# A selective-scan block with its u and B scratch tensors laid out anew in DRAM

### What does this kernel compute?

```python
proj = x @ x_proj_w.T + x_proj_b
dt_r, Bm, C = jnp.split(proj, [D_RANK, D_RANK + N], axis=-1)
dt = jax.nn.softplus(dt_r @ dt_proj_w.T + dt_proj_b)
A = -jnp.exp(A_log)
dA = jnp.exp(jnp.einsum('bld,dn->bldn', dt, A))
dBX = (dt * x)[..., None] * Bm[:, :, None, :]
# scan along l: state[l] = dA[l] * state[l-1] + dBX[l]
attn = jnp.einsum('bln,bldn->bld', C, state)
x = layernorm(x + attn)
x = layernorm(x + x @ (ternary(w) * alpha).T + bias)
```

### What was edited?

`u_scr` becomes (half, part, l, k, tiles x channels) and `b_scr` (chunk, l, k, pairs x tiles x states), where a row of a tile is 16 k + l. The parts in SBUF are reordered to match. A half of u is stored by three DMAs of one part each, and loaded by three that each write one part to all the partitions that hold it (48, 48 and 32), with the source repeated. The blocks stand in another order in `u_stack` and `b_diag`, and `fill` addresses them so. The wait of the C load for its store moves into `c_load`. The diff is cut: the other ScalarE copies, the memsets and the two residual matmuls only change their indices.

```diff
@@ -159,11 +159,11 @@
         ut = sb("ut", [P, H, QL])
         dtt = [sb(f"dtt{k}", [P, H, LC]) for k in range(2)]
         a_first = [sb(f"a_first{k}", [P, H, N, NLS]) for k in range(2)]
-        u_parts = [sb(f"u_parts{q}", [P, QT, 3, D], BF16) for q in range(2)]
-        b_parts = sb("b_parts", [P, LT, PAIRS, N], BF16)
+        u_parts = [sb(f"u_parts{q}", [P, PARTS, QT, D], BF16) for q in range(2)]
+        b_parts = sb("b_parts", [P, PAIRS, LT, N], BF16)
 
         u_stack = [sb(f"u_stack{k}", [P, NBL, D], BF16) for k in range(2)]
-        b_diag = [sb(f"b_diag{k}", [P, NBL, BL, N], BF16) for k in range(2)]
+        b_diag = [sb(f"b_diag{k}", [P, BL, NBL, N], BF16) for k in range(2)]
         c_all = sb("c_all", [P, NG, NLS, G, LS])
         decay = [sb(f"decay{g}", [P, NLS, G, LS]) for g in range(STREAMS)]
         states = [sb(f"states{k}", [P, G, LS]) for k in range(4)]
@@ -216,6 +216,8 @@
 
             def c_load(c, ng, ls, last_mult):
 
+                if (ng, ls) == (0, 0):
+                    sp.wait_ge(S["c_out"], c.times(16, 16))
                 if last_mult is not None:
                     sp.wait_ge(S["prod_ok"], last_mult)
                 src = c_scr[ls, bass.ds(c.times(N, ng * G), G), :].rearrange("g l -> (g l)").partition_broadcast(P)
@@ -223,30 +225,32 @@
 
             def b_save(c):
                 sp.wait_ge(S["b3_ok"], c.times(1, 1))
-                sp.dma_start(b_scr[rows(c)].rearrange("(t p) c n -> p t c n", p=P), b_parts[:]).then_inc(S["b_out"], 16)
+                sp.dma_start(b_scr[c.off].rearrange("l k e -> k l e"),
+                             b_parts[:].rearrange("p c t n -> p (c t n)")).then_inc(S["b_out"], 16)
 
             def b_load(c, part):
 
                 if part == 0:
                     sp.wait_ge(S["b_out"], c.times(16, 16))
-                src = b_scr[rows(c)].rearrange("(k l) c n -> l c k n", l=BL)
                 for l in range(part * BL // 2, (part + 1) * BL // 2):
-                    sp.dma_start(b_diag[c.par][l:P:BL, :, l, :], src[l]).then_inc(S["b_in"], 16)
+                    sp.dma_start(b_diag[c.par][l:P:BL, l, :, :].rearrange("p b n -> p (b n)"),
+                                 b_scr[c.off, l].rearrange("k (c e) -> c k e", c=PAIRS)).then_inc(S["b_in"], 16)
 
             def u_save(c, q):
-                r = rows(c, QL, q * QL)
                 sp.wait_ge(S["u3_ok"], c.times(2, q + 1))
-                sp.dma_start(u_scr[r].rearrange("(t p) c d -> p t c d", p=P),
-                             u_parts[q][:]).then_inc(u_out[q], 16)
+                for part in range(PARTS):
+                    sp.dma_start(u_scr[2 * c.off + q, part].rearrange("l k e -> k l e"),
+                                 u_parts[q][:, part].rearrange("p t d -> p (t d)")).then_inc(u_out[q], 16)
 
             def u_load(c, q):
 
-                r = rows(c, QL, q * QL)
-                sp.wait_ge(u_out[q], c.times(16, 16))
-                src = u_scr[r].rearrange("(k l) c d -> c l k d", l=BL)
-                for p in range(PAIRS):
-                    sp.dma_start(u_stack[c.par][p * BL:(p + 1) * BL, q * (NBL // 2):(q + 1) * (NBL // 2), :],
-                                 src[UPART[p]]).then_inc(u_in[q], 16)
+                sp.wait_ge(u_out[q], c.times(16 * PARTS, 16 * PARTS))
+                for part in range(PARTS):
+                    p0, p1 = UPART.index(part), UPART.index(part) + UPART.count(part)
+                    src = u_scr[2 * c.off + q, part].rearrange("l k e -> l (k e)")
+                    sp.dma_start(u_stack[c.par][p0 * BL:p1 * BL, q * (NBL // 2):(q + 1) * (NBL // 2), :]
+                                 .rearrange("p b d -> p (b d)"),
+                                 src.unsqueeze(0).to_broadcast([p1 - p0, BL, NBL // 2 * D])).then_inc(u_in[q], 16)
 
             def store(c, q):
                 sp.wait_ge(S["out_ok"], c.times(LT, (q + 1) * QT))
@@ -313,11 +317,10 @@
             sp.wait_ge(S["bias_ok"], 2 * PARTS)
             for k in range(PARTS):
                 sp.dma_start(dtw[BIAS_ROW + k:BIAS_ROW + k + 1, :].bitcast(BF16)[:, 0:D],
-                             u_parts[1][BIAS_ROW:BIAS_ROW + 1, 0, k, :]).then_inc(S["bias_set"], 16)
+                             u_parts[1][BIAS_ROW:BIAS_ROW + 1, k, 0, :]).then_inc(S["bias_set"], 16)
             c_save(first)
             sp.wait_ge(S["zero_ok"], 1)
             b_save(first)
-            sp.wait_ge(S["c_out"], 16)
             for ls in range(2):
                 c_load(first, 0, ls, None)
             b_load(first, 0)
@@ -337,7 +340,7 @@
             sp.wait_ge(S["c_out"], 16 * NCH)
             sp.wait_ge(S["b_out"], 16 * NCH)
             for q in range(2):
-                sp.wait_ge(u_out[q], 16 * NCH)
+                sp.wait_ge(u_out[q], 16 * PARTS * NCH)
 
 
         @block.gpsimd
@@ -475,37 +478,37 @@
             def u_part1(c, q):
                 act.wait_ge(S["u_ps"], c.times(2, q + 1))
                 if c.reg is not None or c.off:
-                    act.wait_ge(u_out[q], c.times(16))
+                    act.wait_ge(u_out[q], c.times(16 * PARTS))
                 elif q:
                     act.wait_ge(S["bias_set"], 16 * PARTS)
-                nc.scalar.activation(u_parts[q][:, :, 0, :], tiles(q), ACT.Copy).then_inc(S["u1_ok"], 1)
+                nc.scalar.activation(u_parts[q][:, 0], tiles(q), ACT.Copy).then_inc(S["u1_ok"], 1)
...
@@ -849,18 +852,19 @@
                 n, r = unit(i, s), ring(i, s, 2)
                 h, ng = g % H, g // H
                 if g == 0 and ls in (0, NLS // 2):
-                    pe.wait_ge(u_in[ls // (NLS // 2)], c.times(16 * PAIRS, 16 * PAIRS))
+                    pe.wait_ge(u_in[ls // (NLS // 2)], c.times(16 * PARTS, 16 * PARTS))
                 if g == 0 and ls == 0:
                     pe.wait_ge(S["b_in"], c.times(16 * BL, 16 * BL))
                 if not isinstance(n, int) or n >= 2:
                     pe.wait_ge(S["scan_ok"], n - 1)
                 for k in range(LS // BL):
-                    blk = ls * (LS // BL) + k
+                    u_blk = ls // QT * (NBL // 2) + k * QT + ls % QT
+                    b_blk = k * LT + ls
                     for b in range(G // GB):
                         n0 = ng * G + b * GB
                         last = nc.tensor.matmul(dbx[r][:, b, :, k * BL:(k + 1) * BL].rearrange("p g l -> p l g"),
-                                                u_stack[c.par][:, blk, h * P:(h + 1) * P],
-                                                b_diag[c.par][:, blk, :, n0:n0 + GB],
+                                                u_stack[c.par][:, u_blk, h * P:(h + 1) * P],
+                                                b_diag[c.par][:, :, b_blk, n0:n0 + GB],
                                                 start=(k == 0), stop=(k == LS // BL - 1), skip_group_check=True)
                 last.then_inc(S["dbx_ok"], 1)
 
@@ -1078,7 +1082,7 @@
         a = np.ascontiguousarray(a)
         arrays[f"in_{name}"] = a
         args.append(nc.dram_tensor(f"in_{name}", a.shape, mybir.dt.from_np(a.dtype), kind="ExternalInput").ap())
-    for name, shape, dtype in (("u_scr", (ROWS, 3, D), BF16), ("b_scr", (ROWS, PAIRS, N), BF16), ("c_scr", (NLS, NCH * N, LS), F32)):
+    for name, shape, dtype in (("u_scr", (2 * NCH, PARTS, BL, P // BL, QT * D), BF16), ("b_scr", (NCH, BL, P // BL, PAIRS * LT * N), BF16), ("c_scr", (NLS, NCH * N, LS), F32)):
         args.append(nc.dram_tensor(name, shape, dtype, kind="Internal").ap())
     args.append(nc.dram_tensor("out_y", (ROWS, D), F32, kind="ExternalOutput").ap())
     selective_scan_ternary_kernel(nc, *args)
```

More of the change, by code:

```diff
@@ L477, in u_part1 @@
                 if c.reg is not None or c.off:
-                    act.wait_ge(u_out[q], c.times(16))
+                    act.wait_ge(u_out[q], c.times(16 * PARTS))
                 elif q:
                     act.wait_ge(S["bias_set"], 16 * PARTS)
-                nc.scalar.activation(u_parts[q][:, :, 0, :], tiles(q), ACT.Copy).then_inc(S["u1_ok"], 1)
+                nc.scalar.activation(u_parts[q][:, 0], tiles(q), ACT.Copy).then_inc(S["u1_ok"], 1)
             def u_part2(c, q):
                 act.wait_ge(S["rest_ps"], c.times(4, 2 * q + 1))
-                nc.scalar.activation(u_parts[q][:, :, 1, :], tiles(q), ACT.Copy).then_inc(S["u2_ok"], 1)
+                nc.scalar.activation(u_parts[q][:, 1], tiles(q), ACT.Copy).then_inc(S["u2_ok"], 1)
             def u_part3(c, q):
                 act.wait_ge(S["rest_ps"], c.times(4, 2 * q + 2))
-                nc.scalar.activation(u_parts[q][:, :, 2, :], tiles(q), ACT.Copy).then_inc(S["u3_ok"], 1)
+                nc.scalar.activation(u_parts[q][:, 2], tiles(q), ACT.Copy).then_inc(S["u3_ok"], 1)
             def b_rows():
-                return misc[1][:, 0:LT * PROJ].rearrange("p (t m) -> p t m", t=LT)[:, :, B_ROW:C_ROW].unsqueeze(2)
+                return misc[1][:, 0:LT * PROJ].rearrange("p (t m) -> p t m", t=LT)[:, :, B_ROW:C_ROW].unsqueeze(1)
             def b_part1(c):
```

(16 more changed lines are left out.)

### What did one profiled run look like?

The page is one execution under the profiler, slowest core; times in us unless marked ns, Lnnn a source line. Parts: engine busy times, 40 slices in busy tenths (PEclk is TensorE's granted clock), DMA queues, the critical chain, the costliest instruction groups (busy, mean ns, idle before and its releaser), DMA issues. The chain is left out here.

```text
span 906.9 us, 19671 instructions
## 1 busy us (share of the span) xinstructions
PE 724.2 (80%) x7202; PEld 616.5 (68%) x7202; DVE 762.5 (84%) x984; ACT 606.0 (67%) x1204; POOL 677.8 (75%) x651
## 2 busy tenths in 40 slices
PE   3357788797888879788887979798796979878885
PEld 1146677676777767677767767687776868777773
DVE  6149898989989898998989899898989889889981
ACT  3547486677758666875867687677767767676623
POOL 0038977787878778787878788787878878788980
PEclk8559999999999999999999999999999999999996
DMA  2796959595876949678784957778594877769100
GB/s 72 115 213 92 218 117 182 164 173 159 177 171 115 230 107 170 175 156 186 115 229 105 168 168 168 180 134 213 102 209 120 168 180 177 173 107 207 55 24 24
DMA packets 189061, 136.49 MB, mean 150 GB/s; under 512 B 85218, under 2 KB 168484, under 8 KB 188964
## 3 DMA queue, kind: packets, MB, share of 16 engines
q1 hardware_dynamic: 188964, 135.23, 68.7%
HBM read 111.59 MB, written 23.59 MB: 149 GB/s over the span
## 5 line engine op out<-in xcount | busy, mean ns | idle before, releaser
L410 POOL TENSOR_TENSOR states<-states,c_all 128x1024 f32<-128x1024 f32 x256 | 605.2, 2364 | 36.7
L689 DVE TENSOR_TENSOR_SCAN states<-decay,dbx 128x1024 f32<-128x1024 f32 x256 | 585.1, 2286 | 32.2 <-PE y L889 21.6
L861 PE MATMUL dbx<-b_diag,u_stack 128*128 128x64 bf16 x4096 | 282.5, 251 | 78.9 <-DVE states L689 57.7
L861 PEld LDWEIGHTS dbx<-b_diag,u_stack 128*128 128x128 bf16 x4096 | 251.9, 125 | 122.4 <-DVE states L689 65.6
L436 ACT ACTIVATE decay<-dtt,a_neg 128x508 f32<-128x508 f32 x512 | 333.9, 712 | 0.0
L889 PE MATMUL y<-ident,states 128*128 128x128 f32 x2048 | 277.4, 280 | 3.4 <-POOL states L410 3.4
L889 PEld LDWEIGHTS y<-ident,states 128*128 128x128 f32 x2048 | 241.2, 146 | 19.1 <-issue 8.9
L375 POOL TENSOR_TENSOR past<-a_first,states 128x8 f32<-128x8 f32 x192 | 41.6, 216 | 98.6 <-DVE states L689 97.7
L1002 PE MATMUL misc<-w_ffn,e_t 128*128 128x256 f32 x256 | 75.7, 420 | 0.0
L677 DVE TENSOR_TENSOR dbx<-dbx,past 128x8 f32<-128x8 f32 x256 | 40.8, 159 | 35.2 <-PE dbx L861 24.3
L514 ACT ACTIVATE a_first<-a_first 128x64 f32<-128x64 f32 x32 | 8.4, 263 | 88.4 <-POOL a_first L384 88.4
(11 more groups left out here) (73 smaller groups left out, 615.0 us busy)
## 6 DMA issues: line engine op xcount, KB each, us to landing
c_all<-c_scr SPq DMA_DIRECT2D x128, 512.0 KB, 7.6
u_stack<-u_scr SPq DMA_DIRECT2D x256, 128.0 KB, 5.2
u_scr<-u_parts SPq DMA_DIRECT2D x32, 384.0 KB, 6.0
xt<-in_x_t SPq DMA_DIRECT2D x16, 512.0 KB, 8.1
out_y<-xs SPq DMA_DIRECT2D x32, 256.0 KB, 4.5
b_diag<-b_scr SPq DMA_DIRECT2D x256, 8.0 KB
b_scr<-b_parts SPq DMA_DIRECT2D x16, 128.0 KB, 2.5
c_scr<-proj SPq DMA_DIRECT2D x16, 32.0 KB, 7.4
```

What stands on the lines that cost most here:

```text
L410: nc.gpsimd.tensor_tensor(h[:], h[:], c_all[:, g // H, ls], ALU.mult).then_inc(S["prod_ok"], 1)
L689: nc.vector.tensor_tensor_scan(out=states[r][:].rearrange("p g l -> p (g l)"), data0=decay[g][:, ls].rearrange("p g l -> p (g l)"), data1= ...
L861: last = nc.tensor.matmul(dbx[r][:, b, :, k * BL:(k + 1) * BL].rearrange("p g l -> p l g"), u_stack[c.par][:, blk, h * P:(h + 1) * P], b_d ...
```

### What were the times without the change?

| What | Value |
|---|---|
| median of 3 runs | 909.73 us (908.8 to 909.87) |
| profiled execution, its own time | 908.73 us |
| its span | 906.9 us |
| VectorE busy | 762.5 us (84%) |
| TensorE busy | 724.2 us (80%) |
| GpSimd busy | 677.8 us (75%) |
| ScalarE busy | 606.0 us (67%) |
| DMA queue of SyncE, share of 16 engines | 68.7% |
| packets, bytes | 189061, 136.49 MB |
| u loads, 128 KB each | 256, median 5.2 us from issue to landing |
| u stores, 384 KB each | 32, median 6.0 us |
| C loads, 512 KB each | 128, median 7.6 us |
| b loads, 8 KB each | 256 |

### What did the forecast say?

The prediction took VectorE's scans as the bound before the change and the busiest DMA engine's bytes after it. It summed 910 + 80 (steady state) + 10 (start) = 1000 us, range 895 to 1090.

### Faster or slower?

New time over old: 1.3942, so slower.

| | before | after |
|---|---|---|
| median | 909.26 us (4 runs) | 1267.84 us (4 runs, 1265.58 to 1269.37) |
| ratio | | 1.3942, 95% interval 1.3916 to 1.3969 |
| span of the profiled execution | 906.9 us | 1267.6 us |
| granted TensorE clock, mean | 0.944 | 0.831 |

The kernel became slower by 39%. The page of the changed kernel: busy time by engine, the granted clock and the DMA share in 40 slices, the packets, and SyncE's queue.

A forecast was written before the change was run, and what follows sets the result against it.

The forecast's parts named there:

- the loads would not spread: New u loads: with a broadcast of 3 (or 2) copies outermost in the source, three engines at most carry them.
- The rate of one engine: DMA engines: 25.8 GB/s each of 16, from the c loads in 4 KB pieces, 413 GB/s together.
- sum 56 against 51: Steady-state chunk: busiest engine's u loads 30.5 us, c loads 10.2, other traffic about 15; DMA becomes the bound by 5 us.
- The term for the steady state: All 16 chunks: 5 us more in each, 80 us added to the kernel.
- the store would queue longer behind the first-half load: DMA queue in a chunk: the second-half store already waited 11.7 us behind the first-half load, and that queue grows.
- What else lands behind the loads: Busiest engine, each chunk: x, out, and the u and b traffic (some 176 KB) take about 15 us, an estimate.
- The start: First chunk, where the wait for u is open: the change loses about 10 us.
- The way to the other side: Whole kernel: loads spread, first chunk's waits shrink, steady state stays, end at 898 us; faster was given 0.20.
- a half would land in about 3 us: u loads, if spread over all sixteen engines: a half of 1.05 MB lands in about 3 us instead of 8.5.
- the first chunk's waits shrink by 6 us each: First chunk, if the loads spread: its two waits shrink by 6 us each.

### Why the prediction had the direction and missed the size

The forecast was a slower kernel, at 1000 us; it took 1267.8, where the kernel before took 909.3. The main cause of the measured 358.6 us: the three u loads of each half name a broadcast of 3 (or 2) copies as the source's outermost dimension, and only so many DMA engines carry them. While they ran alone the DMA share was 0.19, which is 3 of 16, at 70 to 78 GB/s. With the same three loads but the 16 rows named first and the copies second, all sixteen engines worked (213 GB/s) and the kernel took 905.6 us and not 1267.8.

- That the loads would not spread was forecast, from the b loads of the kernel before, which have 8 outermost and held the share at 0.36. It was right, though 0.36 by itself, below the 0.50 of eight busy engines, also fits more engines that idle part of the time. The Trainium skill, "DMA: Bandwidth & Descriptors", states in its section on why a DMA increments its semaphore by 16 that the number of engines has to divide the outermost dimensions of both sides. The shares of 0.19 and, at the end of a half, 0.12 agree with it.
- The rate of one engine, taken as 25.8 GB/s from the C loads, was right for three engines: 23 to 26 GB/s.
- The step that failed is the next one, the forecast of a chunk (512 rows) from bytes: "sum 56 against 51: the DMA becomes the bound by 5 us a chunk". It took the busiest engine's bytes as the bound, as if its queue were never empty. A chunk took 74.6 us and not 56. The term for the steady state was 80 us and measured 334 over the 15 chunks between the first and the last second-half load. In place of a full queue the trace shows two waits in each chunk. VectorE stood still for 12.9 us until TensorE, which waited for x behind the first half's u load, delivered y, and for 8.7 us until the second half of u landed: 21.6 us of the 23.6 by which the chunk was longer. Over the kernel, its first chunk included, these two waits of VectorE grew from 21.6 to 220.7 us (for y) and from 24.3 to 199.6 us (for the output of `fill`); with the copies second they were back at 22.3 and 20.4. From 508 to 511 us the DMA share was 0.03, far under the 0.19 of three working engines, so even the busiest ones idled then. For how much of a chunk the busiest engine worked, no view here shows.
- The two waits come round in every chunk since the transfers wait for each other: first-half load, the second half's store, second-half load (28.1 us after the first), its landing (23.5 us), B's store (2.3 us), the b loads and the next first-half store (20.8 us). A half's load lands in 21 to 24 us and stands in that ring twice, the first time through the store that it delays. Before, the loads stood beside the scans with slack, and a chunk took 51 us. Once the slack was used up, most of the landing counted in each turn: with one of three parts spread, a half landed 6.5 us sooner and a chunk was 9.3 us shorter, for two halves.
- That the store would queue longer behind the first-half load was seen, and not put into the sum. In the changed kernel the second-half load is issued 28.1 us after the first, 17.0 before. It was not the place in SyncE's queue that held the store: with the stores issued from ScalarE's queue the second-half load still came after 26.1 us, and the kernel took 1178.6 us, 89 us less. It was the loads ahead of it: with the same three stores on SyncE, the second-half load came 24.4 us after the first of them in the changed kernel, and 8.0 us after it with the copies second.
- The dose agrees: with one of the three parts spread, the busiest engine has 286 KB of a half and not 393, a half lands in 14.4 us and not 20.9, and the kernel took 1122.7 us (one execution).
- What else lands behind the loads was counted by its bytes alone, and its lateness left out, though it is the larger of the two waits. x, issued just after a first-half load, landed in 21.1 us and not 8.1, and TensorE waited 150 us for it in all.
- The start was put at 10 us; the first scan came 12.9 us later than before (62.49 against 49.58 us) and the second half's fill 27.4 us later (85.67 against 58.26).
- The way to the other side, 898 us if the loads spread, rested on the step that a half would land in about 3 us, at the rate of the C loads. That step was wrong as well. With eight spread loads of 8 KB runs a half took 9.85 us at 131 GB/s, and the kernel 911.8 us, no faster than before (ratio 1.0022, 0.9998 to 1.0046). The C loads write 128 partitions, these 16 adjacent ones. With the same loads written to every eighth partition the rate was 197 GB/s and the time 906.1 us. Nor did the first chunk's waits shrink by 6 us each: with the copies second (213 GB/s) a half took 7.7 us where it had taken 10.6, and the first load was issued 2.5 us later than before. Run length, the aim of the new layout, was not what limited the loads. The Trainium skill, "SBUF — State Buffer", section "Door 1: The DMA port swizzle", states that DMA bandwidth goes by how many of 16 ports the partitions reach; by its map 16 adjacent ones reach four, every eighth one eight. The measured 131 and 197 GB/s agree in direction. Four ports at the page's 27.2 GB/s would be an estimate of 109 GB/s; 131 was measured, and the measurement decides.

### What carries over to other kernels?

Before a repeated source is put into one DMA, look at which dimension stands outermost: a broadcast of three copies there left 13 of 16 engines idle while the loads ran alone, and the same data with the rows outermost ran on all of them. When a transfer gets slower, don't ask only whether its engine has the throughput; follow what waits for its landing, and what waits for that, because once a ring of dependent transfers has no slack the delay is paid anew in every turn. And a packet count that falls by 60% was no gain by itself (911.8 us with the loads spread, 910.5 before): look at the rate in a window where the loads run alone, and at how many partitions they write.

### What was not expected of the hardware?

- Sixteen busy engines moved only 131 GB/s in 8 KB runs into 16 adjacent partitions, hardly more than the 120 to 123 GB/s of 512 B pieces; three engines in partitions 16 apart moved 70 to 78 GB/s, three times as much for each engine.
- A store on another engine's queue was not quicker past the loads: 16.6 us from its last issue to the load that waited for it, where u stores of the kernel before landed in 6.0 us (median).
- SyncE's own issue stretched while a first-half load was under way: three u stores took 15.54 us to issue behind it, 1.84 us just ahead of it.
- The granted clock was at 0.50 (1.2 GHz, the lower of its two levels) in the stalls of the start, where TensorE had stood still, and `fill` then took 1.89 us for 16 matmuls, where it takes 1.06 us at 1.00; TensorE's busy time rose from 724 to 770 us as its mean clock fell from 0.944 to 0.831.
